# A fused graph-network, linear-attention and routed feed-forward layer: the key-value sums multiplied into the output projection once, queries divided by their denominators, and the first layer's weights prepared in pieces by other engines

**Profile.** One profiled execution on the slowest core, in us unless ns is written; L12 is line 12 of the kernel. 1 busy time (PEld: TensorE's weight loads), 2 busy tenths in 40 slices (PEclk: granted clock), 3 DMA queues, 4 the chain that ended last, 5 costly groups with the idle time before them and its releaser, 6 DMA issues.

```text
span 571.5 us, 13818 instructions
## 1 busy us (share of the span) xinstructions
PE 518.0 (91%) x4688; PEld 443.5 (78%) x4688; DVE 436.4 (76%) x1156; ACT 249.5 (44%) x672; POOL 231.1 (40%) x340
## 2 busy tenths in 40 slices
PE   1788969969999999999999999999999885999995
PEld 1456746758899998889989888998889764888884
DVE  4668399868799999999998999998999773374303
ACT  0457356843555554455554455554455312422230
POOL 5770397202334444543444543444543225202502
PEclk9989799988999999999999999999999877899999
DMA  8733311223210011110011111111110003200301
GB/s 257 257 113 103 110 46 53 71 84 117 87 58 28 30 58 55 55 55 29 31 50 55 55 55 36 36 38 55 55 42 30 1 29 101 62 0 28 94 7 37
DMA packets 30092, 36.61 MB, mean 64 GB/s; under 512 B 4008, under 2 KB 25333, under 8 KB 29930
## 3 DMA queue, kind: packets, MB, share of 16 engines
q1 hardware_dynamic: 26826, 29.90, 16.1%
q0 software_dynamic: 2128, 5.22, 3.0%
q10 hardware_dynamic: 1104, 1.06, 0.7%
HBM read 21.84 MB, written 14.32 MB: 63 GB/s over the span
## 4 chain that ended last, share of the span: by engine, by line
PE 52%; DVE 20%; issue 12%; POOL 7%; ACT 3%; DMA 3%; DVEq 1%; POOLq 0%; ACTq 0%; SPq 0%
DVE e L921 8%; PE bank L1574 6%; PE bank L1437 6%; PE bank L1447 5%; PE bank L1534 5%; PE bank L1585 5%; PE bank L1536 5%; PE bank L1354 3%; PE bank L1402 3%; DMA xn<-in_x 2%; POOL e L470 2%; PE bank L1506 1%; ACT hid L720 1%; PE bank L1456 1%; PE bank L1508 1%
## 5 line engine op out<-in xcount | busy, mean ns | idle before, releaser
L921 DVE TENSOR_TENSOR e<-iota_n,blk 128x1024 f16<-128x1024 f16 x320 | 183.2, 633 | 1.1 <-ACT blk L665 0.4
L1534 PE MATMUL bank<-xn,adj 128*128 128x257 f16 x400 | 91.5, 276 | 0.9 <-issue 0.9
L1536 PE MATMUL bank<-xn,adj 128*128 128x256 f16 x400 | 91.4, 275 | 0.0
L675 ACT ACTIVATE adj<-bank 128x320 f16<-128x320 f32 x152 | 58.6, 441 | 67.2 <-PE bank L1402 67.2
L1447 PE MATMUL bank<-w,hid 128*128 128x256 f32 x320 | 78.1, 388 | 0.0
L720 ACT ACTIVATE hid<-bank,colt,w1rt 128x128 f32<-128x128 f32 x160 | 60.0, 459 | 27.6 <-PE bank L1437 27.6
L1447 PEld LDWEIGHTS bank<-w,hid 128*128 128x128 f32 x320 | 58.7, 193 | 6.4
L1437 PE MATMUL bank<-x1t,w 128*128 128x128 f16 x960 | 59.5, 224 | 0.4 <-issue 0.4
L1402 PEld LDWEIGHTS bank<-e 128*128 128x128 f16 x1216 | 53.1, 100 | 6.6 <-issue 0.4
L1437 PEld LDWEIGHTS bank<-x1t,w 128*128 128x128 f16 x960 | 56.5, 101 | 0.6 <-issue 0.5
L1402 PE MATMUL bank<-e 128*128 128x80 f16 x1216 | 56.4, 202 | 0.3 <-ACT adj L675 0.3
(11 more groups left out here) (228 smaller groups left out, 980.1 us busy)
## 6 DMA issues: line engine op xcount, KB each, us to landing
xq_d<-hid SPq DMA_DIRECT2D x40, 128.0 KB, 1.7
io<-xq_d SPq DMA_DIRECT2D x40, 128.0 KB, 2.2
xb_d<-xb SPq DMA_DIRECT2D x20, 256.0 KB, 2.1
io<-in_x SPq DMA_DIRECT2D x19, 128.0 KB, 2.1
out<-xb SPq DMA_DIRECT2D x19, 128.0 KB, 1.9
f<-in_f SPq DMA_DIRECT2D x2, 1024.0 KB, 8.1
xn<-in_x SPq DMA_DIRECT2D x3, 640.0 KB, 12.6
rowt<-in_rows SPq DMA_DIRECT2D x1, 1152.5 KB, 8.1
```

Source lines behind the costliest of these rows:

```text
L675: A.activation(adj[:, a.par, :, w * WPU * W:(w + 1) * WPU * W], pW[w % 2][:, 0:WPU * KEYS].rearrange("p (d c) -> p c d", c=NT), ACT.Copy). ...
L921: i = V.tensor_tensor(oh[:, w % OH, :, :].rearrange("p e (m r) -> p e m r", r=DUP), iota_n[:, 0:n].rearrange("p (m r) -> p m r", r=DUP).un ...
L1534: T.matmul(pG[:, 0:D + 1], adj[:, a.par, c, :], xn16[:, c, D:2 * D + 1], start=(c == 0), stop=False)
L1536: i = T.matmul(pG[:, 0:D], adj[:, a.par, c, :], xn16[:, c, 0:D], start=False, stop=(c == NT - 1))
```

**Old kernel.**

| | before |
|---|---|
| median of three runs | 569.56 us |
| profiled execution, its own time | 573.19 us |
| its span | 571.5 us |
| TensorE matmul (PE) busy | 518.0 us, 91% |
| VectorE (DVE) busy | 436.4 us, 76% |
| ScalarE (ACT) busy | 249.5 us, 44% |
| GpSimd (POOL) busy | 231.1 us, 40% |
| chain that ended last | PE 52%, DVE 20%, issue 12%, POOL 7% |

**Task.**

```python
q = (x @ Wq + bq).reshape(Bq, Lq, NHEAD, D_HEAD)      # 8 heads of 32
k, v = ...                                            # the same with Wk, Wv
q_phi, k_phi = _phi(q), _phi(k)                       # where(x > 0, x + 1, exp(x))
kv = jnp.einsum('blhd,blhe->bhde', k_phi, v)
k_sum = k_phi.sum(axis=1)
z = 1.0 / (jnp.einsum('blhd,bhd->blh', q_phi, k_sum) + 1e-06)
out = jnp.einsum('blhd,bhde,blh->blhe', q_phi, kv, z)
out = out.reshape(Bq, Lq, D_MODEL) @ Wo + bo
x = _layernorm(x + out, ln1_g, ln1_b)
ff = jax.nn.relu(x @ W1 + b1) @ W2 + b2
```

**Change tried.** Per tile of the second pass: `heads` multiplies the queries with the key sums alone (4 columns for each half, where it was 132). ACT spreads the 8 reciprocals over 256 columns (`rd`), TensorE transposes them into `pG`, VectorE multiplies them with the stored queries (`queries`), and the projection reads that product (`qn`) with `wo`, which by then holds the key-value sums times the output projection. `at_in` and `at_t` shrink from 512 to 256 columns. The product with `wo` is made once, behind the first tile's aggregation: two transposes, a copy, two matmuls, a copy.

In the first pass: the squares of `W1` are summed in four pieces in steps 3 and 4 (one operation at step 9 before), the matmuls for the hidden offset are done in steps 5 and 6 (step 10 before), the scale follows in step 7, and `W1`'s high part is made by ACT and its low part by VectorE, in eight pieces each, from step 9 on; GpSimd's six operations on `W1` are gone. The edge columns of group 0 are made in step 12 (11 before); those of group 1 move from step 13 to behind the first tile's aggregation, to groups 2 to 4.

```diff
-FIND = 11
+FIND = 12
+PIECE = 256
...
@@ gpsimd
-            for k in range(DK):
-                by = w1sg[:, k:k + 1].broadcast_to([P, H])
-                G.tensor_tensor(w1[:, 0, k, :], f1[:, k, :], by, ALU.mult).then_inc(s["w1h"], 1)
-                G.tensor_tensor(f1[:, k, :], f1[:, k, :], by, ALU.mult).then_inc(s["w1g"], 1)
-                pool.wait_ge(s["w1h"], k + 1)
-                pool.wait_ge(s["w1g"], k + 1)
-                G.tensor_tensor(w1[:, 1, k, :], f1[:, k, :], w1[:, 0, k, :], ALU.subtract).then_inc(s["w1l"], 1)
@@ scalar
+            def high_part(h):
+                k, c = h // 4, h % 4 * PIECE
+                A.activation(w1[:, 0, k, c:c + PIECE], f1[:, k, c:c + PIECE], ACT.Copy,
+                             scale=w1sg[:, k:k + 1]).then_inc(s["w1h"], 1)
...
-                if n in (FIND, FIND + 2):
-                    source_columns((n - FIND) // 2)
+                if n in (FIND - 3, FIND - 2, FIND - 1, FIND + 1):
+                    if n == FIND - 3:
+                        act.wait_ge(s["w1r"], 5)
+                    for h in range(2):
+                        high_part((0, 1, 2, None, 3)[n - FIND + 3] * 2 + h)
...
                 if not after_first(st):
-                    for g in range(2, WG):
+                    act.wait_ge(s["kvt"], 1)
+                    A.activation(kvt[:, :, :].rearrange("p k f -> p (k f)"), bank[0][:, 0:D], ACT.Copy).then_inc(s["kvtc"], 1)
+                    act.wait_ge(s["mo"], 1)
+                    A.activation(wo[:, :, :].rearrange("p k f -> p (k f)"), bank[1][:, :], ACT.Copy).then_inc(s["moc"], 1)
+                    for g in range(1, WG):
                         source_columns(g)
...
+                if t1.real():
+                    act.wait_ge(s["dnc"], t1.done())
+                    wait(act, s["T1"], t1.back(1).done())
+                    A.activation(rd[:, :].rearrange("p (h f) -> p h f", h=HEADS),
+                                 den[:, 1, :].unsqueeze(2).broadcast_to([P, HEADS, DH]), ACT.Copy).then_inc(s["rdx"], 1)
...
-                    A.activation(at_t[:, :, :].rearrange("p k q -> p (k q)"), pX[:, :], ACT.Copy).then_inc(s["T1c"], 1)
+                    A.activation(at_t[:, :, :].rearrange("p k q -> p (k q)"), pX[:, 0:D], ACT.Copy).then_inc(s["T1c"], 1)
@@ vector
+            def squares(h):
+                k, c = h // 2, h % 2 * 2 * PIECE
...
+                i = V.tensor_tensor_reduce(out=w1[:, 1, k, c:c + 2 * PIECE], in0=f1[:, k, c:c + 2 * PIECE],
+                                           in1=f1[:, k, c:c + 2 * PIECE], scale=1.0, scalar=0.0, op0=ALU.mult, op1=ALU.add,
+                                           accum_out=w1sq[:, h:h + 1])
...
+            def low_part(h):
+                k, c = h // 4, h % 4 * PIECE
+                dve.wait_ge(s["w1h"], h + 1)
+                V.scalar_tensor_tensor(out=w1[:, 1, k, c:c + PIECE], in0=f1[:, k, c:c + PIECE], scalar=w1sg[:, k:k + 1],
+                                       in1=w1[:, 0, k, c:c + PIECE], op0=ALU.mult,
+                                       op1=ALU.subtract).then_inc(s["w1l"], 1)
...
             def heads_and_mean(t):
-                lk = Chain(dve, s["atc"], 4, t.i)
+                lk = Chain(dve, s["atc"], 3, t.i)
                 dve.wait_ge(s["num"], t.done())
-                state = pN[:, 0:DK * CW].rearrange("p (k c) -> p k c", k=DK)
-                lk(V.tensor_scalar(den[:, 0, :].rearrange("p (k h) -> p k h", k=DK), state[:, :, P:CW], 1e-6, None,
-                                   ALU.add))
-                lk(V.reciprocal(den[:, 1, :], den[:, 0, :]))
-                wait(dve, s["T1"], t.back(1).done())
-                V.tensor_tensor(at_in[:, 2:4, :].rearrange("p k (h f) -> p k h f", h=HPC),
-                                state[:, :, 0:P].rearrange("p k (h f) -> p k h f", h=HPC),
-                                den[:, 1, :].rearrange("p (k h) -> p k h", k=DK).unsqueeze(3).broadcast_to(
-                                    [P, DK, HPC, DH]), ALU.mult).then_inc(s["att"], 1)
+                wait(dve, s["rdx"], t.back(1).done())
+                lk(V.tensor_scalar(den[:, 0, :], pN[:, 0:HEADS], 1e-6, None, ALU.add))
+                V.reciprocal(den[:, 1, :], den[:, 0, :]).then_inc(s["dnc"], 1)
                 dve.wait_ge(s["agg"], t.done())
...
+            def queries(t):
+                dve.wait_ge(s["T1"], t.done())
+                wait(dve, s["OG"], t.back(1).done())
+                dve.wait_ge(s_q[t.par], (t.half + 1) * 16)
+                V.tensor_tensor(qn[:, :, :].rearrange("p k q -> p (k q)"), qs[:, t.par, :], pG[:, 0:D],
+                                ALU.mult).then_inc(s["att"], 1)
...
                 if a.real() and after_first(a):
                     one_hots(a, 4)
+                if t1.real():
+                    queries(t1)
@@ tensor
+            def offset_of_hidden(m):
...
+                for k in range(DK):
+                    i = T.matmul(pE[1][:, 8 + m:9 + m], f1[:, k, m * P:(m + 1) * P], ln1c[:, 1, k:k + 1], start=(k == 0),
+                                 stop=(k == DK - 1))
...
             def qkv(st):
+                if st.n in (5, 6):
+                    for m in range(4):
+                        offset_of_hidden((st.n - 5) * 4 + m)
...
                 for k in range(DK):
-                    i = T.matmul(pN[:, k * CW:(k + 1) * CW], qs[:, a.par, k * P:(k + 1) * P], kvm[:, k, :],
+                    i = T.matmul(pN[:, k * HPC:(k + 1) * HPC], qs[:, a.par, k * P:(k + 1) * P], kden[:, k, :],
                                  start=True, stop=True)
...
                 if t1.real():
-                    pe.wait_ge(s["att"], t1.done())
                     pe.wait_ge(s["aggr"], t1.done())
                     wait(pe, s["x1l"], t1.back(1).done())
-                    for k in range(4):
+                    if not after_first(t1):
+                        pe.wait_ge(s["scop"], WG)
+                    pe.wait_ge(s["rdx"], t1.done())
+                    for k in range(DK):
+                        T.transpose(pG[:, k * P:(k + 1) * P], rd[:, k * P:(k + 1) * P], ident[:, :])
+                    for k in range(DK):
                         i = T.transpose(pX[:, k * P:(k + 1) * P], at_in[:, k, :], ident[:, :])
                     i.then_inc(s["T1"], 1)
...
+                    pe.wait_ge(s["att"], t1.done())
                     for k in range(DK):
-                        i = T.matmul(pN[:, 0:D], at_t[:, 2 + k, :], wo[:, k, :], start=(k == 0), stop=(k == DK - 1))
+                        i = T.matmul(pN[:, 0:D], qn[:, k, :], wo[:, k, :], start=(k == 0), stop=(k == DK - 1))
                     i.then_inc(s["OG"], 1)
...
-                    wait(pe, s["aggr"], a.back(1).done())
+                    wait(pe, s["att"], a.back(1).done())
...
-                        for g in range(2, WG):
+                        for k in range(DK):
+                            i = T.transpose(bank[0][:, k * P:(k + 1) * P], kvm[:, k, :], ident[:, :])
+                        i.then_inc(s["kvt"], 1)
+                        for g in range(1, WG):
+                            if g == WG - 1:
+                                pe.wait_ge(s["kvtc"], 1)
+                                for k in range(DK):
+                                    i = T.matmul(bank[1][:, k * D:(k + 1) * D], kvt[:, k, :], wo[:, k, :], start=True, stop=True)
+                                i.then_inc(s["mo"], 1)
                             transpose_edges(g)
```

More of the change, by code:

```diff
@@ L229, in gps_layer @@
         ksum = sb("ksum", [P, DK])
-        kvm = sb("kvm", [P, DK, CW])
+        kvm = sb("kvm", [P, DK, P])
+        kden = sb("kden", [P, DK, HPC])
         qs, at = over(io_m, 0, [P, 2, D])
@@ L237, in gps_layer @@
         den = sb("den", [P, 2, HEADS])
-        at_in = sb("at_in", [P, 4, P])
-        at_t = sb("at_t", [P, 4, P])
+        rd = sb("rd", [P, D])
+        qn = sb("qn", [P, DK, P])
+        at_in = sb("at_in", [P, DK, P])
+        at_t = sb("at_t", [P, DK, P])
         r1 = sb("r1", [P, D])
@@ L247, in gps_layer @@
         ln1c = sb("ln1c", [P, 2, DK])
-        w1sq = sb("w1sq", [P, 2])
+        w1sq = sb("w1sq", [P, 5])
         w1tot = sb("w1tot", [P, 2])
@@ L256, in gps_layer @@
         ht, at = over(hid_m, 0, [P, HK, P])
+        kvt, _ = over(hid_m, at, [P, DK, P])
         r2 = sb("r2", [P, D])
@@ L318, in gps_layer @@
         pW, pG, pX, pN, pH, pY = bank[0:2], bank[2], bank[3], bank[4], bank[5:7], bank[7]
-        pS, pK = [[b[:, u * TPW * GW:(u + 1) * TPW * GW] for b in (bank[7], bank[7], bank[5], bank[6], bank[7])]
+        pS, pK = [[b[:, u * TPW * GW:(u + 1) * TPW * GW] for b in (bank[7], bank[3], bank[5], bank[6], bank[7])]
                   for u in range(2)]
@@ L324, in gps_layer @@
             var rstd xn_ready x16 x16c xT xTc KV kvb kc kneg kexp kphi Q qb qneg qexp
-            qphi acc kvm cov flag etr tot blkc oh win Aev agg num att atc aggr T1 T1c OG
```

(99 more changed lines are left out.)

**After the run.** The edit saved 1.6% of the run time.

The changed kernel took 560.4 us (median of four runs, 559.20 to 561.96) beside 569.64 us for the kernel before: a ratio of 0.984, with an interval of 0.980 to 0.988, or about 9 us less. The profiled execution took 560.37 us, with a span of 558.6 us (571.5 before).

The account below looks back on a forecast made before the run. VectorE was taken to bound the second pass and a stretch of the first. Second pass -2.5, first pass -3.5 and between +1.5 gave -4.5, with a little of TensorE's share about -5.5 us: 564 us, from 556 to 570.

Parts of the forecast that it names:

- the stall of the first pass: First pass: the chain's wait for W1's squares and offset, 1.89 + 4.67 us, was to go.
- First pass: about -3.5 us: First pass in total: stall and slow matmuls gone, squares, offset matmuls and low parts added, about 3.5 us saved.
- about 1.5 for GpSimd's lighter load: First pass, where VectorE is the limit: GpSimd's lighter load was to take about 1.5 us off the low parts' cost.
- The stall and the slow matmuls go, -8.3; squares and matmuls come back, +3: First pass: losing the wait and slow-clock matmuls saves 8.3 us; squares and offset matmuls at earlier steps cost about 3.
- Low parts, +3.5 us: First pass: eight low parts of W1 on VectorE, at up to 0.563 us each, were to add 3.5 us.
- In the second pass VectorE sets the pace; -2.5 us over 20 tiles: Second pass: VectorE is the limit and saves about one link, 0.16 us per tile, about 2.5 us over 20 tiles.
- The head matmuls shrink from 0.53 to perhaps 0.3 us: Second pass, per tile on TensorE: worth 5 us if TensorE set the pace, but mostly expected back as waiting.
- Between the passes, +1.5 us: Between the passes: one more edge column, 0.49 us, and transposes, copies and product partly in series add 1.5 us.
- The way to the other side: Second pass: reciprocals crossing engines before the projection cost 0.3 us per tile, losing 6 us, about 573 us; slower: chance 0.14.

Follow-up runs that it names:

- the attention part alone: The kernel before with only the second pass's new head products, reciprocals and folded output projection, first pass as before: 567.19 us, ratio 0.997.
- the first-pass part alone: The kernel before with only the changed W1 squares, offset, scale, high and low parts and edge columns, attention as before: 559.29 us, ratio 0.983.

**Why the prediction was right in direction and range, and where its sum was wrong.**

**The outcome and its cause.** The time fell from 569.6 to 560.4 us because GpSimd no longer works on `W1` beside VectorE in a stretch where VectorE sets the pace. With the high and low parts of `W1` made by GpSimd's six operations again and all else as changed, the kernel took 569.62 us, the time before, and its second pass began 9.8 us later than in the changed kernel. While they run, an operation of VectorE that reads its data from SBUF and takes 0.41 us by itself shows 1.2 to 2.4 us; in the trace of before this adds up to 8.7 of the 11.0 us by which the first pass got shorter. The Trainium skill states this in "SBUF — State Buffer", section "SBUF: two separate sides": VectorE and GpSimd share one pair of ports, and whichever starts first holds it for its whole instruction; on VectorE's side this concerns operations in a 2-port mode and, beside a GpSimd instruction that reads SBUF, those with two SBUF inputs. The traces agree: VectorE's long operations end with those of GpSimd, and the one that reads one input from PSUM kept its 0.41 us in the same stretch.

That the time lay within the forecast of 564 us, from 556 to 570, owes something to luck: the prediction gave this cause 1.5 us, and counted on 5.3 us from the stall of the first pass and 2.5 us from the second pass for a gain that came mainly from this cause.

**"First pass: about -3.5 us."** This is the step that failed. The first pass got 11.0 us shorter, and alone it brought the kernel to 559.3 us, beside 568.75 us before. The term that was mis-sized is "about 1.5 for GpSimd's lighter load": it measured 8.7 us in the trace of before, and 9.8 us when GpSimd's operations were put back. The slow operations were visible before: one of VectorE's 256-column operations (line 902) had a mean of 0.563 us over 20 times, where it takes 0.41 us undisturbed, and a mean of that kind hides that one of them took 1.8 us. The prediction took that mean as an operation's price and did not ask for its spread.

**"The stall and the slow matmuls go, -8.3; squares and matmuls come back, +3."** The net of this, -5.3 us, was too much; about 3 us were seen. With the squares, the offset and the scale late again, and the parts still on ScalarE and VectorE, the second pass began 3.1 us later than in the changed kernel and the whole took 561.9 us, 1.5 us more, although the chain again showed 4.73 us of offset matmuls and a projection of 3.36 us. In the changed kernel the offset matmuls cost 1.95 + 1.68 us in their new place, and a projection behind them took 2.98 us at a granted clock of 0.55 instead of the 1.72 us of others.

**"Low parts, +3.5 us."** Near in size as busy time: eight operations, 0.514 us on average, 4.1 us of VectorE in all. But little of it was on the path: seven of the eight run after 67 us, where the chain of the changed kernel runs through TensorE and no longer through VectorE.

**"In the second pass VectorE sets the pace; -2.5 us over 20 tiles."** The amount came out, partly by luck, and the picture was half right. The prediction's own 0.16 us a tile would make 3.2 us over 20 tiles, not 2.5. In the 14 rolled periods the time fell by 0.17 us each, 2.5 us in all; the waits of TensorE ahead of the head products, listed with 1.5 us over seven times in 200 to 450 us before, are no longer listed. With the attention part alone the rolled periods fell by as much. But the periods of steps 2 to 5 are 16.74 us in both kernels: there TensorE sets the pace, and nothing was won.

**"The head matmuls shrink from 0.53 to perhaps 0.3 us."** This step missed as well. They went to 0.42 us and the matmuls behind them grew by 0.10, so that TensorE won 0.01 us per tile. That the saving would not show was forecast, but for the wrong reason: not because it would come back as waiting, but because there was none. The Trainium skill gives in "TensorE: Matmul & The Clock Gate", section "LDWEIGHTS (loading the stationary operand)", a load time of columns/1.2 ns, an estimate of 107 ns for 128 columns, which the trace agrees with: the four passes took 105 ns each with 4 columns to multiply.

**"Between the passes, +1.5 us."** Measured: 1.9 us beside the kernel before. The granted clock blurs this step: from the first aggregation to the feed-forward of step 2 it took 23.4 us both before and with the attention part alone, 25.3 us in the changed kernel and 21.2 us with the first-pass part alone. In the changed kernel 2.6 us of it are a wait for ScalarE, which copies the product and four edge columns before it spreads the first reciprocals (chain of the kernel after):

```profile
117.34 0.60 ACT wo L720
117.94 1.27 ACT scol L679 x4
119.23 0.72 ACT blk L662 x2
119.95 0.65 ACT adj L672 x2
120.60 0.31 ACT rd L737
```

Without the attention part the same place had a wait of 1.7 us for VectorE, so the longer wait explains 0.9 of the 4.1 us between these two. Another 2.9 us is the first aggregation itself: 7.4 us, the first 5.9 of them at a granted clock of 0.50, the lower of the clock's two levels (1.2 GHz), against 4.5 us at 1.00. In the kernel before it took 6.2 us. So the attention part won 1.6 us by itself and nothing measurable on top of the other part (560.4 against 559.3 us, in different sets of runs). Why the clock was lower in that place in one kernel and not in the other stays open.

**The way to the other side** was that the reciprocals' path over four engines would cost 0.3 us per tile. It did not: no wait for `rd` or `qn` is listed for TensorE but the one at the first tile.

**What to carry to other kernels.**

Where VectorE is busy without a gap and yet its ordinary operations differ by a factor of four in length, ask what GpSimd is doing at that moment, and read durations one by one, not by their mean: here a wait for the other engine was counted as busy time (2.35 us shown for an operation of 0.41). Moving elementwise work from GpSimd to ScalarE, and even to the engine that sets the pace, can be a gain, if GpSimd's version holds that engine up for longer than the work itself takes: here 4.1 us of VectorE's busy time, most of it where TensorE had become the limit, replaced 8.7 us of blocked time where VectorE was the limit. Before counting a narrower matmul as a saving, check whether its passes are already as short as their weight loads allow: 0.105 us each here with 4 columns.

**What the runs showed of the hardware that was not expected.**

- Six GpSimd operations of 1024 columns (1.9 to 2.3 us each) held VectorE up for 8.7 us; GpSimd's own operations hardly differed between the kernels (1.89 to 2.33 us for most of them). In the rerun with them, a single operation of VectorE, of 1280 columns, took 3.18 us beside 1.48 us for the same one in the kernel before. The block went the other way too: GpSimd's last operation, issued while that one ran, took 3.19 us where its like took 2.12.
- In the same stretch an operation of VectorE with one PSUM input kept its 0.41 us.
- An f32 head product of 128 x 128 weights cost as much with 4 columns as with 132: 2.25 against 2.26 us together with the matmuls behind it.
